# Splitting the relational stage's first matrices in another order, on VectorE, ScalarE and TensorE

### What does this kernel compute?

```python
x = x + gnn0(norm(x))
x = x + experts(norm(x))          # 64 experts, top 8, w1, w3, w2
# relational layer, on h = norm(x)
weight = einsum('rb,bio->rio', w_comp, bases)      # 32 relations from 8 bases of 512x512
msg    = einsum('ni,rio->rno', h, weight)[etype, src] * norm_of_edge
x = x + segment_sum(msg, dst) + h_bias
x = x + binned(norm(x))           # 8 matrices W of 512x512, one chosen for each node
```

### Which lines change?

It does five things. ScalarE splits the last unit's rows (`y_hi`) before it rounds basis matrix 0, where that rounding stood first. VectorE's two `matrix_lo` calls move from the place ahead of the layer norm to the place behind the transpose: number 0 before the low half of the rows, number 1 behind it. The copy of the transposed rows' high half is cut in two: ScalarE takes one PSUM bank and VectorE the other. The first base product does all its high by high products first, and waits for the matrix's low half only behind them. The dummy row ahead of the transpose grows from 20 to 26 products. The arithmetic is the same, with the order of two kinds of partial products changed.

```diff
@@ -247,6 +247,7 @@
         s_h2, s_cused, s_yzhi, s_yzlo, s_h3, s_h3T, s_h3Tsb = (sem(n) for n in (
             "h2_made", "cells_used", "based_hi", "based_lo", "h3_made",
             "h3T_done", "h3T_copied"))
+        s_h2Thi = sem("h2T_hi_copied")
         s_fin, s_out = sem("result_made"), sem("result_stored")
 
         KEYS = (EC + 3) // 4
@@ -589,8 +590,8 @@
                     c = slice(half * U // 2, (half + 1) * U // 2)
                     sc.copy(wsp[:, b % 2, 0, c], ring13[:, b % NS, c]).then_inc(s_uhi, 1)
 
+            y_hi(UNITS - 1)
             matrix_hi(0)
-            y_hi(UNITS - 1)
             matrix_hi(1)
 
             act.wait_ge(s_ovtab, 1)
@@ -613,7 +614,7 @@
 
 
             act.wait_ge(s_h2T, 1)
-            sc.copy(hT3[:, 0], ps[:, 6:8, :].rearrange("p a (k n) -> p (a k) n", k=2)).then_inc(s_h2Tsb, 1)
+            sc.copy(hT3[:, 0, 0:2], ps[:, 6, :].rearrange("p (k n) -> p k n", k=2)).then_inc(s_h2Thi, 1)
             cells_hi(0)
             cells_hi(1)
 
@@ -943,9 +944,7 @@
                 dve.wait_ge(s_ahi, b + 1)
                 v_.tensor_tensor(cells(1, b), atab[:, :, :, b], cells(0, b).bitcast(fp32), ALU.subtract).then_inc(s_alo, 1)
 
-            matrix_lo(0)
             y_lo(UNITS - 1)
-            matrix_lo(1)
 
             nov = dve.value_load(ov_i[0:1, NOVMAX:NOVMAX + 1], min_val=0, max_val=NOVMAX - 1)
             dve.wait_ge(s_comb, UNITS)
@@ -974,9 +973,13 @@
             for t in range(T):
                 v_.tensor_scalar(h[:, t, :], xcur[:, t, :], mv[:, t, 0:1], rstd[:, t:t + 1],
                                  ALU.subtract, ALU.mult).then_inc(s_h2, 1)
-            dve.wait_ge(s_h2Tsb, 1)
+            dve.wait_ge(s_h2T, 1)
+            v_.tensor_copy(hT3[:, 0, 2:4], ps[:, 7, :].rearrange("p (k n) -> p k n", k=2)).then_inc(s_h2Thi, 1)
+            matrix_lo(0)
+            dve.wait_ge(s_h2Thi, 2)
             v_.tensor_tensor(hT3[:, 1], ps[:, 6:8, :].rearrange("p a (k n) -> p (a k) n", k=2),
                              hT3[:, 0].bitcast(fp32), ALU.subtract).then_inc(s_h2Tsb, 1)
+            matrix_lo(1)
             dve.wait_ge(s_b1, 16)
             for t in range(T):
                 link(v_.tensor_tensor(xcur[:, t, :], xcur[:, t, :], bias1_sb[:, :], ALU.add))
@@ -1348,21 +1351,23 @@
                 return [wsp[:, e % 2, part, k * D:(k + 1) * D] for part in range(2)]
 
 
-            keep_clock_up(20)
+            keep_clock_up(26)
 
             def based_place(b, t):
                 return ps[:, 2 * (b % 2) + t, :]
 
             def first_base_product():
 
-                pe.wait_ge(s_ulo, 2)
-                pe.wait_ge(s_h2Tsb, 1)
-                for t in range(T):
-                    for k in range(K):
-                        for part in range(2):
+                pe.wait_ge(s_uhi, 2)
+                pe.wait_ge(s_h2Thi, 2)
+                for part in range(2):
+                    if part == 1:
+                        pe.wait_ge(s_ulo, 2)
+                    for t in range(T):
+                        for k in range(K):
                             mm(based_place(0, t), hT3[:, 0, k, t * P:(t + 1) * P], unit_parts(0, k)[part],
                                start=k == 0 and part == 0, stop=False, skip_group_check=True)
-                pe.wait_ge(s_h2Tsb, 2)
+                pe.wait_ge(s_h2Tsb, 1)
                 for t in range(T):
                     for k in range(K):
                         last = mm(based_place(0, t), hT3[:, 1, k, t * P:(t + 1) * P], unit_parts(0, k)[0],
```

### What does the profiler show before the change?

The page is one execution under the profiler, slowest core; times in us unless marked ns, Lnnn a source line. Parts: engine busy times, 40 slices in busy tenths (PEclk is TensorE's granted clock), DMA queues, the critical chain, the costliest instruction groups (busy, mean ns, idle before and its releaser), DMA issues.

```text
span 440.8 us, 7644 instructions
## 1 busy us (share of the span) xinstructions
PE 397.9 (90%) x2675; PEld 242.4 (55%) x2676; DVE 211.7 (48%) x546; ACT 120.9 (27%) x181; POOL 129.4 (29%) x227
## 2 busy tenths in 40 slices
PE   1979889999999999999779799697699999989997
PEld 1547735448455454444325344342388888858885
DVE  5967854942223233233203212215798654586663
ACT  1522623121222122122102111115135535403330
POOL 2000079914445545446455000001395000000000
PEclk9998769996999999999969989989889999999999
DMA  8999947999999999999999999999795944000001
GB/s 250 331 408 409 279 114 288 352 388 381 323 400 362 385 400 402 399 400 406 400 400 400 411 410 410 410 407 420 275 390 190 377 130 157 0 1 1 0 1 48
DMA packets 42203, 131.32 MB, mean 298 GB/s; under 512 B 9568, under 2 KB 9568, under 8 KB 41504
## 3 DMA queue, kind: packets, MB, share of 16 engines
q1 hardware_dynamic: 35696, 125.33, 74.6%
q0 software_dynamic: 5440, 4.34, 4.0%
q10 hardware_dynamic: 1040, 1.30, 1.2%
HBM read 126.08 MB, written 4.87 MB: 297 GB/s over the span
## 4 chain that ended last, share of the span: by engine, by line
PE 68%; SPq 11%; DMA 8%; DVE 8%; issue 3%; ACT 1%; DVEq 0%
PE ps L1175 16%; PE ps L1137 7%; PE ps L1138 7%; PE ps L1139 7%; PE ps L1189 7%; PE ps L1148 6%; SPq L306 4%; PE ps L1199 4%; DMA ring<-in_L_ffn_w_dram 4%; DMA ring<-in_L_gnn_bases_dram 4%; SPq L300 2%; SPq L298 2%; SPq L323 2%; PE ps L1054 2%; PE ps L1363 2%
## 5 line engine op out<-in xcount | busy, mean ns | idle before, releaser
L1175 PE MATMUL ps<-ring,pair_arena 128*64 128x512 f32 (+1 forms) x512 | 100.0, 659 | 13.6 <-DMA ring<-in_L_ffn_w_dram 12.9
L1175 PEld LDWEIGHTS ps<-ring,pair_arena 128*64 128x64 f32 (+1 forms) x512 | 28.5, 135 | 71.8 <-issue 70.2
L867 DVE SCALAR_TENSOR_TENSOR pair_arena<-ps,slot_weight,pair_arena 128x256 f32<-128x256 f32 x26 | 12.6, 483 | 106.4 <-ACT pair_arena L547 106.3
L461 POOL DMA_INDIRECT cell_table<-csum_now,idx_now x34 | 53.4, 1570 | 8.6 <-issue 7.2
L1189 PE MATMUL ps<-ring,pair_arena 128*64 128x512 f32 (+1 forms) x256 | 47.9, 598 | 0.8 <-DMA ring<-in_L_ffn_w_dram 0.8
L1148 PEld LDWEIGHTS ps<-pair_arena 128*128 128x128 bf16 x624 | 37.2, 117 | 20.5 <-issue 20.4
L547 ACT ACTIVATE pair_arena<-ps 128x256 f32<-128x256 f32 x26 | 10.0, 385 | 129.5 <-PE ps L1175 129.5
L1137 PE MATMUL ps<-split_units,split_arena 128*128 128x512 f32 x112 | 43.7, 390 | 0.0
L1139 PE MATMUL ps<-split_units,split_arena 128*128 128x512 f32 x112 | 43.6, 389 | 0.0
L1138 PE MATMUL ps<-split_units,split_arena 128*128 128x512 f32 x112 | 43.6, 389 | 0.0
L1148 PE MATMUL ps<-pair_arena 128*128 128x128 bf16 x624 | 41.1, 224 | 2.3 <-DVE pair_arena L797 2.3
(11 more groups left out here) (256 smaller groups left out, 534.3 us busy)
## 6 DMA issues: line engine op xcount, KB each, us to landing
ring<-in_L_ffn_w_dram SPq DMA_DIRECT2D x192, 512.0 KB, 13.9
ring<-in_L_gnn_bases_dram SPq DMA_DIRECT2D x16, 512.0 KB, 10.6
ring<-in_L_ffn_W_dram SPq DMA_DIRECT2D x16, 512.0 KB, 5.8
cell_table<-prologue_constants SPq DMA_DIRECT2D x16, 256.5 KB, 13.4
areg<-cell_table POOLq DMA_DIRECT2D x1, 2048.0 KB, 9.5
extra<-cell_table POOLq DMA_DIRECT2D x1, 2048.0 KB, 13.6
extra<-in_L_ffn_w_dram SPq DMA_DIRECT2D x3, 512.0 KB, 6.5
pair_arena<-in_L_gnn_weight_dram SPq DMA_DIRECT2D x1, 1024.0 KB, 6.6
```

The source lines that it names most:

```text
L461: gp.indirect_dma_start(out=tables[odd], out_offset=bass.IndirectOffsetOnAxis(ap=idx_now[:, odd:odd + 1], axis=0), in_=csum_now[:, odd], i ...
L1175: last = mm(ps[rows, 2, :], xg[:, k, rows], w13.rearrange("p (a k m) -> p a k m", a=2, k=K)[:, :, k, :], start=k == 0, stop=k == K - 1)
```

### How long did it take before?

| what | value |
|---|---|
| time, median of 3 runs | 444.65 us (442.07 to 445.7) |
| the profiled execution | 442.6 us, span 440.8 us |
| mean granted TensorE clock | 0.948 |
| TensorE busy | 397.9 us (90%) |
| VectorE busy | 211.7 us (48%) |
| GpSimd busy | 129.4 us (29%) |
| last combine product starts | 306.94 us |
| first base product starts | 317.79 us |
| base product 1 starts | 326.12 us |
| links product 0 starts | 331.56 us |

### What did the forecast say?

VectorE's list, slowed beside GpSimd's additions, was to hold links product 0 until 338.2, with TensorE bounding the work behind. 444.65 + 6.6 + 1 gave about 452; the prediction was 451.5 us, range 446.5 to 456.

### What happened to the run time?

Run time went up by 1.9%.

The changed kernel takes 450.75 us (median of 6 runs, 448.85 to 453.38), the kernel before 441.84 us (6 runs, 440.68 to 445.7). The ratio is 1.019, with a 95% interval of 1.0142 to 1.0237: slower by some 8 to 9 us. The first three runs of before, on which the forecast stood, lay above the later ones, so the change is larger than the distance from 444.65 suggests. The profiled execution took 452.63 us, the second longest of the six, with a span of 450.9 us at a mean granted clock of 0.942.

What follows compares the result with a forecast made beforehand.

Steps and rivals of the forecast that it cites:

- A small gain ahead of the norm, some 1.2 us: Ahead of the norm: last combine starts 0.37 us earlier, VectorE goes on near 307.8, norm and transpose come 1.2 us earlier.
- A base product that starts near 316.1 us: Behind the transpose: the split copy saves about 0.4 us more, so TensorE could start the first base product near 316.1.
- A longer dummy row that keeps the clock off its lower level: Ahead of the transpose: the longer dummy row should avoid the 0.50 clock at which the first base product began.
- VectorE's list decides when links product 0 starts: Links product 0 waits for VectorE's list, grown by four `matrix_lo` halves, until 338.2: 6.6 us later than before.
- A lower clock behind the new waits, counted as 1 us: New TensorE waits of 2 to 5 us may lower the clock; a third to a half of 2.7 us is counted.
- The work behind can't win it back: Behind links product 0 the work is bound by TensorE, which can't recover the 6.6 us later start.
- The strongest way to the other side: GpSimd's eight additions set the contention: moved halves cost near 1.2 us each, VectorE's list ends near 331, time 443.5 us.
- both additive terms: The two amounts added to 444.65: 6.6 us for links product 0's later start, 1 us for the lower clock.

### Why was the prediction right, and where a step and two terms missed?

The measured cause: four subtractions for the low halves of the first two matrices moved from a stretch in which GpSimd is idle into one in which it adds tables. There they take 1.9 to 3.1 us each, 10.7 us together, instead of 1.2 us each. VectorE's list ahead of the first links product ends at 339.7 us instead of 329.8; before, it had 1.7 us to spare, and now TensorE waits 5.9 us for it. With these subtractions alone moved the kernel took 451.08 us; with all other parts of the change kept and the order of the splits put back it took 442.0 us, against 441.68 us for the kernel before. With GpSimd's additions cut down to a few cells, the changed kernel took 439.81 us and the kernel before 440.85 us, so without the contention the move costs nothing that these runs can tell.

- **A small gain ahead of the norm, some 1.2 us.** It came, as 0.96 us: VectorE's sum started at 308.11 instead of 309.07. The last combine product started 3.35 us behind the last expert product's start instead of 3.72, the 0.37 us that had been read from the rows. The forecast let the sum start right at the combine's modelled end, at 307.8, and it started 0.3 us later.
- **A base product that starts near 316.1 us.** It started at 316.52, against 317.79 before. The split copy was counted with 0.4 us; from the transpose's end to the product it took 0.88 us instead of 1.19, a gain of 0.3 us.
- **A longer dummy row that keeps the clock off its lower level.** This step failed. With 26 dummies and waits of 0.9 us before the transpose and 0.9 us behind it, the first eight products still took 3.59 us at a granted clock of 0.53. The Trainium skill, on its page TensorE: Matmul & The Clock Gate, section What's actually happening, says that a clock gate follows how busy TensorE has been recently. The trace agrees for the wait of 5.9 us, behind which the granted clock was 0.50, but these short waits show no such simple tie: the changed kernel with the additions cut had the same dummies and waits of 0.8 and 0.9 us, and its first eight products took 2.1 us at 1.00. The miss cost nothing here, as TensorE had to wait 2.0 us for VectorE behind those products anyway.
- **VectorE's list decides when links product 0 starts.** Right, and it is the core of the forecast. The terms, forecast against measured, in us: first matrix 5.0 and 5.79, low half of the rows 1.2 and 1.21, second matrix 5.0 and 4.93, biases 4.0 and 4.94, cells 5.6 and 5.36, low half of the based rows 1.3 and 1.22. The mis-sized terms are the first matrix and the biases, 0.8 and 0.9 us short. The prices came from pairs whose first operation had been cheap. In the kernel before, the two biases took 1.48 and 2.48 us: the first followed a subtraction from PSUM, came 1.2 us into one of GpSimd's additions, and had only the rest of it to wait for. In the changed kernel both came behind operations that had themselves waited, and took 2.53 and 2.37 us. In the same way the pair of matrix halves read at 4.59 us was 1.61 and 3.05 us, and the first matrix now took 2.82 and 3.04 us. Links product 0 started 8.2 us later than before, not 6.6 us.
- **A lower clock behind the new waits, counted as 1 us.** The effect was there and nearly twice that size. The waits, forecast at 2 to 5 us each, were 2.0 and 5.9 us; nine of the twelve products behind the second ran at 1.2 GHz, where a third to a half of the dozen's loss had been counted, and the way from them to the next norm took 55.34 us instead of 53.53. With dummy products put into the wait it took 53.38 us, so that this part, and only this part, is the clock's.
- **The work behind can't win it back.** Right: the last stage took 55.78 us, against 55.71 us before.
- **The strongest way to the other side, that GpSimd's eight additions set the whole price, so that the moved halves cost 1.2 us each and the time is 443.5 us.** It fell: the four took 10.7 us, and the biases and cells behind them 10.3 us, against 9.6 us before. With one matrix put back, two operations fewer on the list, the product started 29.3 us behind the combine instead of 33.1 us.

The forecast of 451.5 us lies close to the measured 450.75 us partly by luck. Its terms, 444.65 and 6.6 and 1, come to 452.25, and nothing was named for the 0.75 us less. It stood on the 444.65 us of the first three runs; the kernel before came down to 441.84 us over six runs, and the change added 8.9 us by the medians. In the traces both additive terms, the later start and the clock, had been put too low, by 1.6 and 0.8 us. The base that was too high hid this.

The Trainium skill, page SBUF — State Buffer, section Who interferes with whom, says that a VectorE instruction with two inputs in SBUF contends with a GpSimd instruction that reads SBUF, and that the one that issues second is blocked for the whole of the other. The traces agree. The bias additions took 0.70 us each with GpSimd's work cut and 2.47 us each, on average, beside it, while the low half of the transposed rows, which has one input in PSUM, took 1.21 us in both cases.

### What carries over to other kernels?

Before moving work off the chain that ends last, ask which engine it will share its new place with, and which consumer waits at the end of the list that it joins. Here 4.7 us of VectorE work left the front of the norm, gained 1 us, and came back as 10.7 us ahead of another product. Beside GpSimd's additions an operation with both inputs in SBUF was priced by the length of the neighbour's instruction, so such work belongs where GpSimd idles, or should have one input in PSUM. Read such a price from single operations: a pair's mean hides that the first one may find the neighbour half done. The wait of 5.9 us on TensorE also cost about 2 us of lower clock behind it.

### What did the runs show of the hardware that was not expected?

GpSimd and VectorE took turns instruction by instruction. In the changed kernel the ends of GpSimd's eight additions and of VectorE's eight operations with both inputs in SBUF alternate without exception: an addition ended at 321.00, the second half of matrix 0 at 322.08, the next addition at 323.97. VectorE's operations, of 0.7 to 1.2 us each with GpSimd's work cut, were stretched to 1.9 to 3.1 us, and GpSimd's additions as well, from 2.1 us for the first to about 3 us for those beside the subtractions of matrices.

The normalising operation, with one tensor input, was caught too. With the order of the splits put back, GpSimd's additions began at 313.10 us, while VectorE was writing the normalised rows; the two operations there took 2.82 us instead of 1.00, and TensorE waited 1.5 us for the second half of the transpose. Links product 0 then started 25.46 us behind the combine product, against 24.62 us in the kernel before; how much of that is due to this was not isolated.

The clock at the first base product differed between executions with the same code ahead of it and near-equal waits: eight products took 3.59 us in the changed kernel and 2.09 us in the same kernel with dummies added further on. In both, TensorE had waited 0.9 us ahead of the transpose and 0.9 us behind it. What set the clock there is left open.
